# Two edge networks read their rows from one joined buffer, and the leaky slope becomes an absolute value plus a linear score

## The diff under test

Source and target rows now lie side by side in one buffer (`joined`, 64 words a row); the turns on PE read a quad straight from it, and DVE's copies in each turn go. The source rows of the third network are multiplied by their factor all at once ahead of the pass. The leaky slope max(z, 0.2 z) is taken as 0.6 z + 0.4 |z|: ACT writes 0.4 |z| from PSUM, and the attention-weighted sum of 0.6 z comes as two more columns of the product with `gw3` (34 instead of 32 wide); ACT copies these to a 33rd place of each head's row, with a weight of 1, ahead of the sum.

```diff
+RES = FEAT + HEADS
+        joined_words = sb("joined", [P, T * (HF + 1)])
+        src_wide = joined_words[:, 0:T * (FEAT + 1)].rearrange("p (t f) -> p t f", f=FEAT + 1)
+        A_sum = joined_words[:, T * (FEAT + 1):].rearrange("p (t f) -> p t f", f=FEAT)
+        joined = joined_words[:, T:].rearrange("p (t f) -> p t f", f=HF)
+        J_src, J_dst = joined[:, :, 0:FEAT], joined[:, :, FEAT:HF]
...
+        JOIN_PIECES = [(143, T), (71, 143), (34, 71), (15, 34), (5, 15), (0, 5)]
+        def window_place(layer, q):
+            return [WINDOW_ORDER[layer].index(w) for w, (first, width, _) in enumerate(WINDOWS)
+                    if first <= 4 * q < first + width][0] + 1
...
             def slope(q, slot):
                 act.wait_ge(a_mm, q + (1 + SLOTS))
                 act.wait_ge(a_used, q + 1)
-                nc.scalar.activation(leaky[:, slot], banks[2 + slot][:].rearrange("p (t g) -> p t g", t=4)
-                                     [:, :, HF:2 * HF], ACT.Copy, scale=NEG_SLOPE).then_inc(a_act, 1)
-
+                nc.scalar.activation(bent[:, slot, :, :, 0:FEAT], banks[2 + slot][:].rearrange(
+                    "p (t w h f) -> p t w h f", t=4, w=2, h=HEADS)[:, :, 1], ACT.Abs, scale=BENT)
                 act.wait_ge(res_mm, q + (1 + SLOTS))
-                nc.scalar.copy(A_dst[:, bass.ds(q * 4, 4), :], banks[4 + slot][:, 0:P].rearrange("p (t f) -> p t f", f=FEAT)
-                               ).then_inc(res_used, 1)
+                both = banks[4 + slot][:, 0:4 * RES].rearrange("p (t f) -> p t f", f=RES)
+                nc.scalar.copy(bent[:, slot, :, :, FEAT], both[:, :, FEAT:RES]).then_inc(a_act, 1)
+                nc.scalar.copy(A_dst[:, bass.ds(q * 4, 4), :], both[:, :, 0:FEAT]).then_inc(res_used, 1)
...
             def turn_cat(q, slot):
-                pe.wait_ge(e_cat, q + 1)
+                pe.wait_ge(e_cat, window_place(0, quad_of(q)))
                 pe.wait_ge(e_catT, q + 1)
                 for j in range(2):
-                    last = turn(banks[slot][:, j * P:(j + 1) * P],
-                                cat[:, slot, 2 * j:2 * j + 2, :].rearrange("p t f -> p (t f)"), P)
+                    t = 4 * quad_of(q) + 2 * j
+                    last = turn(banks[slot][:, j * P:(j + 1) * P], joined[:, t:t + 2, :].rearrange("p t f -> p (t f)"), P)
...
             def turn_cat3(q, slot):
-                pe.wait_ge(a_cat, q + 1)
+                pe.wait_ge(a_cat, window_place(1, q))
...
-                    last = turn(banks[slot][0:HF + 1, j * P:(j + 1) * P], cat3[:, slot, j, :], P)
+                    last = turn(banks[slot][0:HF, j * P:(j + 1) * P], joined[:, 4 * q + j, :], P)
...
             def project(q, slot):
...
-                    last = nc.tensor.matmul(banks[4 + slot][:, j * FEAT:(j + 1) * FEAT],
+                    last = nc.tensor.matmul(banks[4 + slot][:, j * RES:(j + 1) * RES],
                                             cat3_rows[:, slot, j * P:(j + 1) * P], gw3_rows[:], start=True, stop=True)
...
+            for a, b in JOIN_PIECES:
+                step(tt(J_src[:, a:b, :], A_src[:, a:b, :], bcast(r1[:, a:b], FEAT), ALU.mult))
+            spread(J_dst, A_dst, A_msg)
...
-            def bring_rows(turn, slot):
-                q = quad_of(turn)
-                v.wait_ge(e_turned, turn + 1)
-                v.tensor_copy(cat[:, slot, :, 32:64], quad(A_sum, q))
-                tt(cat[:, slot, :, 0:32], quad(A_src, q), bcast(r1[:, bass.ds(q * 4, 4)], FEAT), ALU.mult).then_inc(e_cat, 1)
...
-            def bring_both(q, slot):
-                v.wait_ge(a_turned, q + 1)
-                v.tensor_copy(cat3[:, slot, :, 0:32], quad(A_src, q))
-                v.tensor_copy(cat3[:, slot, :, 32:64], quad(A_sum, q)).then_inc(a_cat, 1)
 
             def score(q, slot):
...
-                done(tt(leaky[:, slot], banks[2 + slot][:].rearrange("p (t g) -> p t g", t=4)[:, :, HF:2 * HF],
-                        leaky[:, slot], ALU.max), a_leaky, q + 1)
-
                 en_rf = en_rf.rearrange("p t (h f) -> p t h f", h=HEADS)
+                weighed = bent[:, slot].rearrange("p t h f -> p t (h f)")
+                done(tt(weighed, weighed, mid(attn_words[:], 4), ALU.mult), a_weighed, q + 1)
                 total(quad_max[:, slot], en_rf, ALU.max)
-                done(tt(leaky[:, slot], leaky[:, slot], mid(attn_rep[:], 4), ALU.mult), a_weighed, q + 1)
-                tt(en_rf, en_rf, bcast(quad_max[:, slot], FEAT), ALU.subtract)
-                total(quad(pair_a, q), leaky[:, slot].rearrange("p t (h f) -> p t h f", h=HEADS)).then_inc(a_used, 1)
+                done(total(quad(pair_a, q), bent[:, slot]), a_leaky, q + 1)
+                tt(en_rf, en_rf, bcast(quad_max[:, slot], FEAT), ALU.subtract).then_inc(a_used, 1)
```

More of the change, by code:

```diff
@@ L30 @@
 NEG_SLOPE = 0.2
+LINEAR, BENT = (1 + NEG_SLOPE) / 2, (1 - NEG_SLOPE) / 2
+RES = FEAT + HEADS
 ENDS = 8
@@ L131, in gnn_kernel @@
         A_dst = sb("A_dst", [P, T, FEAT])
-        src_words = sb("A_src", [P, T * (FEAT + 1)])
-        src_wide = src_words[:].rearrange("p (t f) -> p t f", f=FEAT + 1)
+        joined_words = sb("joined", [P, T * (HF + 1)])
+        src_wide = joined_words[:, 0:T * (FEAT + 1)].rearrange("p (t f) -> p t f", f=FEAT + 1)
         A_src = src_wide[:, :, 0:FEAT]
-        A_sum = sb("A_sum", [P, T, FEAT])
+        A_sum = joined_words[:, T * (FEAT + 1):].rearrange("p (t f) -> p t f", f=FEAT)
+        joined = joined_words[:, T:].rearrange("p (t f) -> p t f", f=HF)
+        J_src, J_dst = joined[:, :, 0:FEAT], joined[:, :, FEAT:HF]
         def edge_rows(words, width):
@@ L225, in gnn_kernel @@
         gtmp = sb("gtmp", [HF + 1, HF])
-        attn_rep = sb("attn_rep", [P, HF])
+        attn_words = sb("attn_rep", [P, HF + HEADS])
+        attn_rep = attn_words[:].rearrange("p (h f) -> p h f", h=HEADS)
         gw1 = sb("gw1", [P, P])
-        gw3_rows = sb("gw3", [P, FEAT])
+        gw3_rows = sb("gw3", [P, RES])
         gw3 = gw3_rows[0:HF + 1, :]
@@ L380, in gnn_kernel @@
         cv = carver(work_flat)
-        cat = cv(P, SLOTS, 4, 2 * FEAT)
         catT, hidT2 = cv(P, SLOTS, PAIR), cv(P, SLOTS, PAIR)
@@ L393, in gnn_kernel @@
         cv = carver(tmp_flat)
-        cat3 = cv(P, SLOTS, 4, HF + 1)
         cat3_rows = cv(P, SLOTS, 4 * P)
-        catT3 = cat3_rows[0:HF + 1]
+        catT3 = cat3_rows[0:HF]
         rf = cv(P, SLOTS, 4, HF)
-        leaky = cv(P, SLOTS, 4, HF)
+        bent_words = cv(P, SLOTS * 4 * HEADS, FEAT + 1)
+        bent = bent_words.rearrange("p (s t h) f -> p s t h f", s=SLOTS, t=4)
         first_rows, msgT = cv(P, ENDS, HF), cv(P, GATHER_CHUNK * FEAT)
@@ L490, in window_count @@
             return 16 * sum(WINDOWS[w][2] for w in WINDOW_ORDER[layer][i % SLOTS:i + 1:SLOTS])
+        JOIN_PIECES = [(143, T), (71, 143), (34, 71), (15, 34), (5, 15), (0, 5)]
+        assert all(T + HF * a >= (FEAT + 1) * b for a, b in JOIN_PIECES[1:])
+        def window_place(layer, q):
+            return [WINDOW_ORDER[layer].index(w) for w, (first, width, _) in enumerate(WINDOWS)
+                    if first <= 4 * q < first + width][0] + 1
         STEPS = len(moves_of(*WINDOWS[1][1:])) + 1
@@ L599, in _ @@
                 (gtmp[HF:HF + 1, :], g_b2d.rearrange(row, a=1)),
-                (attn_rep[:], attn[0].rearrange("h f -> (h f)").partition_broadcast(P)),
+                (attn_rep[:, :, 0:FEAT], attn[0].partition_broadcast(P)),
                 (gb1[:], g_b1.partition_broadcast(P)),
@@ L929, in norm_steps, with norm @@
                 return square, take_root
-            def norm(of, scale=1.0 / FEAT, bias=eps_t):
-                in_turn(*norm_steps(of, scale=scale, bias=bias))
+            def norm(of, squares):
+                in_turn(*norm_steps(of, squares))
             def square_sources():
@@ L1086, in _ @@
             next_root(THREE_VAR / FEAT, three_eps)
-            norm(A_dst)
+            norm(A_dst, A_msg)
             for slot in range(SLOTS):
@@ L1145, in copy_turned3 @@
                 act.wait_ge(a_mm, q + 1)
-                nc.scalar.copy(catT3[:, slot, :], banks[slot][0:HF + 1, :]).then_inc(a_catT, 1)
+                nc.scalar.copy(catT3[:, slot, :], banks[slot][0:HF, :]).then_inc(a_catT, 1)
             def slope(q, slot):
@@ L1747, in _ @@
             step(v.memset(gw3_rows[:], 0.0))
-            tt(gw3[d, :], gw1[d, d], ident[d, d], ALU.add)
-            v.tensor_copy(gw3[HF:HF + 1, :], gb1[HF:HF + 1, :])
+            tt(gw3[d, 0:FEAT], gw1[d, d], ident[d, d], ALU.add)
+            v.tensor_copy(gw3[HF:HF + 1, 0:FEAT], gb1[HF:HF + 1, :])
+            v.memset(attn_rep[:, :, FEAT:], 1.0)
+            weights = diag[0:HF + 1, 0:HF].rearrange("p (h f) -> p h f", h=HEADS)
+            step(tt(weights, gw2[:, HF:2 * HF].rearrange("p (h f) -> p h f", h=HEADS),
+                    attn_rep[0:HF + 1, :, 0:FEAT], ALU.mult))
+            step(total(end_col[0:HF + 1, 0:HEADS], weights))
+            ts(gw3[:, FEAT:RES], end_col[0:HF + 1, 0:HEADS], LINEAR, ALU.mult)
```

(72 more changed lines are left out.)

## The program it belongs to

```python
# third layer (L2_gnn)
e_feat = concat([x[src], x[dst], edge_attr])
v = relu(e_feat @ W1 + b1) @ W2 + b2
x = layernorm(x + maximum(segment_max(v, dst), x))
# fourth layer (L3_gnn), H = 2 heads of F = 32
en, ev = (x @ W2s + b2s)[src], (x @ W2d + b2d)[dst]
e = sum(leaky_relu(en + ev, 0.2) * attn, axis=-1)
ee = exp(e - segment_max(e, dst)[dst])
alpha = ee / segment_sum(ee, dst)[dst]
msg = softmax(en * r_feat * alpha, axis=-1)
rst = (x + sum_over_heads(segment_sum(msg, dst))) @ W1 + b1
x = layernorm(x + rst)
```

## Baseline

| what | value |
|---|---|
| time, median of 3 runs | 1889.1 us (1876.86 to 1892.13) |
| the profiled execution: its time, its span | 1897.56 us, 1895.8 us |
| busy share: DVE, POOL, PE, ACT | 72%, 70%, 40%, 26% |
| chain that ended last, by engine | POOL 53%, issue 17%, DVE 17%, PE 5%, ACT 1% |
| of it, the output scatter (POOL, L899) | 10% |
| output scatters, mean of one | 196, 1127 ns |
| third network, 1230 to 1280 us: DVE, PE, ACT busy | 41.92, 31.65, 19.11 us of 50 |
| third network, 1280 to 1360 us: DVE, PE, ACT busy | 62.52, 46.70, 31.31 us of 80 |
| fourth network, 1480 to 1530 us: DVE, PE, ACT busy | 42.24, 32.22, 16.05 us of 50 |
| last stretch, 1680 to 1896 us: POOL, DVE busy | 165.85, 85.86 us of 216 |
| DVE idle before the fourth network's first product (L1503, 49 times) | 58.4 us, of it "issue" 42.2 |

### Its profile

One profiled execution on the slowest core, in us unless ns is written; L12 is line 12 of the kernel. 1 busy time (PEld: TensorE's weight loads), 2 busy tenths in 40 slices (PEclk: granted clock), 3 DMA queues, 4 the chain that ended last, 5 costly groups with the idle time before them and its releaser, 6 DMA issues.

```text
span 1895.8 us, 14642 instructions
## 1 busy us (share of the span) xinstructions
PE 749.8 (40%) x3676; PEld 562.4 (30%) x3676; DVE 1356.5 (72%) x2592; ACT 488.4 (26%) x1014; POOL 1334.6 (70%) x1923
## 2 busy tenths in 40 slices
PE   7913556521540005606425000565406565752230
PEld 3302222210220004506325000465305565752130
DVE  9965999967998645784655963588764889885710
ACT  7823211100111013413324200244201233433100
POOL 8878888888788876856787378830188806688786
PEclk9956887875775557857659555778656667675565
DMA  8167311111102002313213320000001100110000
GB/s 320 33 207 257 120 32 28 31 23 17 31 14 69 21 19 80 133 45 115 76 66 137 134 101 6 6 21 20 30 12 24 26 23 26 33 32 12 9 11 10
DMA packets 62559, 114.24 MB, mean 60 GB/s; under 512 B 26077, under 2 KB 47112, under 8 KB 61688
## 3 DMA queue, kind: packets, MB, share of 16 engines
q1 hardware_dynamic: 24304, 80.96, 11.8%
q0 software_dynamic: 32192, 12.76, 4.6%
q10 hardware_dynamic: 5960, 19.43, 2.8%
HBM read 60.87 MB, written 55.21 MB: 61 GB/s over the span
## 4 chain that ended last, share of the span: by engine, by line
POOL 53%; issue 17%; DVE 17%; PE 5%; another core or an unknown queue 4%; ACT 1%; DMA 1%; SPq 0%; POOLq 0%; ACTq 0%; DVEq 0%
POOL A_dst L764 12%; POOL A_src L764 12%; POOL out L899 10%; POOL gtmp L754 6%; POOL work L764 4%; POOL out_short L764 3%; POOL A_msg L841 3%; DVE work L1503 3%; DVE A_dst L1503 2%; PE bank L1254 2%; POOL A_msg L764 1%; DVE stat L1514 1%; DVE A_msg L2288 1%; PE bank L1367 1%
## 5 line engine op out<-in xcount | busy, mean ns | idle before, releaser
L754 POOL MEMSET gtmp<- 64x64 f32 x886 | 148.8, 168 | 256.7 <-DMA table<-A_dst 150.0
L1514 DVE TENSOR_REDUCE work<-work 128x80 f32<-128x1280 f32 (+3 forms) x147 | 205.3, 1431 | 85.1 <-issue 39.0
L764 POOL DMA_INDIRECT A_dst<-in_x,dst_i x196 | 224.9, 1147 | 57.4 <-POOL gtmp L754 42.3
L899 POOL DMA_INDIRECT out<-A_dst,out_i x196 | 220.8, 1127 | 59.9 <-issue 30.9
L1329 PE MATMUL bank<-w2fold,work 128*128 128x384 f32 x392 | 186.1, 621 | 172.2 <-DVE work L1503 147.3
L764 POOL DMA_INDIRECT A_src<-x_pos,A_tmp x140 | 146.1, 1044 | 40.5 <-POOL gtmp L754 28.2
L1254 PE MATMUL bank<-ident,work 128*128 128x128 f32 (+1 forms) x294 | 63.1, 326 | 268.3 <-ACTq L1014 139.6
L1329 PEld LDWEIGHTS bank<-w2fold,work 128*128 128x128 f32 x392 | 87.3, 240 | 270.4 <-issue 235.1
L1503 DVE TENSOR_TENSOR work<-bank,work 128x384 f32<-128x384 f32 (+1 forms) x294 | 154.2, 602 | 0.2
L1367 PE MATMUL bank<-nodes_w,small 128*128 128x128 f32 (+1 forms) x784 | 121.4, 314 | 71.6 <-ACT small L1025 41.1
L994 ACT ACTIVATE work<-A_tmp,b1col,w1col 65x256 f32<-65x256 f32 x98 | 58.8, 601 | 328.9 <-PE bank L1329 243.0
(11 more groups left out here) (396 smaller groups left out, 2367.4 us busy)
## 6 DMA issues: line engine op xcount, KB each, us to landing
work<-in_x SPq DMA_DIRECT2D x26, 960.0 KB
x_pos<-A_sum SPq DMA_DIRECT2D x13, 990.0 KB
out<-work ACTq DMA_DIRECT2D x13, 960.0 KB
A_tmp<-ew_turned_rows ACTq DMA_DIRECT2D x49, 130.0 KB
table<-A_dst SPq DMA_DIRECT2D x2, 3136.0 KB
edge_sums<-A_dst SPq DMA_DIRECT2D x2, 3136.0 KB
table<-A_dst SPq DMA_DIRECT2D x13, 448.0 KB
A_tmp<-in_edge_attr_2x SPq DMA_DIRECT2D x49, 112.0 KB
```

The costliest lines, as they stand in the source:

```text
L754: pool.memset(tile, 0.0).then_inc(cleared, 1)
L764: pool.indirect_dma_start(out=column(t), out_offset=None, in_=of, in_offset=bass.IndirectOffsetOnAxis(ap=idx[:, t:t + 1], axis=0), bounds_ ...
L899: pool.indirect_dma_start(out=out, out_offset=bass.IndirectOffsetOnAxis(ap=out_i[:, t:t + 1], axis=0), in_=A_dst[:, t, :], in_offset=None, ...
L1514: return v.tensor_reduce(out=o, in_=a, axis=AX, op=op)
```

## On the chip

Faster: a run takes 3.0% less time than it did.

The changed kernel takes 1831.8 us (median of 10 runs, 1818.1 to 1838.3) where the kernel before takes 1891.6 us (median of 10, 1872.4 to 1896.0): the ratio is 0.970 with a 95% interval of 0.966 to 0.974, 57 us less by this ratio and 60 us by the medians.

What follows compares the result with a forecast made beforehand. A chain was taken to bound the kernel: DVE through the third network, POOL's gathers, DVE and the PE-ACT loop to the fourth's first finished piece, POOL's scatters. 18 + 14 + 3 - 1 (small additions) = 34 us; 1889 becomes 1855, range 1828 to 1884.

Steps and rivals of the forecast that it cites:

- Third network, forecast 18 us: Third network: a 225 ns copy and a 285 ns product leave DVE in each of 49 turns, 25 us; 18 us gained.
- The scaling ahead of the pipeline: Third network: scaling the whole source array, seven 896-wide pieces of about 1.1 us, moves to where DVE waits for gathers.
- 14 + 3 us: Fourth network: 14 us from about 16 turns with DVE 95% busy, all removed time counting; 3 us from earlier turns.
- The 3 us of the early turns: Fourth network's earlier turns, DVE busy 23.48 of 50 us: copies leave the PE, ACT, DVE loop; 3 us gained despite score waits.
- The way to the other side: Fourth network: second product's 1.75 us plus some 0.27 us of ACT over 25 turns, 50 us lost, some 1905 us; slower: 0.09.
- The maximum, forecast as 0.415 us a turn: Fourth network: the maximum leaves DVE, 415 ns of the 0.89 us removed per turn; all counts while DVE is 95% busy.
- the later turns: Fourth network, turns after the first 25 to 32 of 49: hidden behind POOL's scatters, so no gain counted.

Runs made afterwards that it cites:

- second trace: Kernel before and changed kernel, each unchanged, traced again on the chip of later runs: 1870.7 us (one run) and 1816.4 us (ratio 0.970).
- the gaps: Kernel before, rows in their old place, DVE waiting for its own last scan after every 8 scans of a train: 1854.5 us, ratio 0.990.

## Looking back

### Why the prediction was right within its range, with one of two causes left out

The kernel got 60 us faster by the medians, from 1891.6 to 1831.8 us (57 us by the ratio, 0.970). Two causes made it: the copies that no longer stand between DVE and TensorE (33 us), and the new place of the rows, which frees two gathers of POOL that were blocked (19 to 25 us). The prediction had only the first. It forecast 1855 us, a gain of 34 us, with a range of 1828 to 1884 us. The range holds the time, 4 us above its lower end; as nothing in it was drawn up for the second cause, that is luck.

- **The larger cause: the copies in each turn.** With only the copies put back into the changed kernel, the ratio to the kernel before is 0.988 instead of 0.970: 33 us, give or take some 10. That is nearly the whole 34 us forecast, but not by the forecast's terms: about 9 us of it lie behind the first scatter, where none were forecast, and the two networks give less than their terms. The terms were sums of durations, 68.5 us over all turns, and DVE's busy time fell by only 40 us.
- **Third network, forecast 18 us.** With the copies back this stage is 15.7 us longer. Nearly right. The scaling ahead of the pipeline, forecast as seven pieces of 1.1 us, came as six of unequal width, 7.5 us in all.
- **Fourth network up to its first finished piece, forecast 14 + 3 us.** The stage is 12.5 us shorter than in the kernel before on the same chip (187.9 to 175.4). The size is three quarters of the forecast, and the reason given was wrong: it was said that DVE, 95% busy, is the limit there, so that all of its removed time counts. With the same copies left on DVE, but read by nobody, that stage is only 0.9 us longer than in the changed kernel, and the whole kernel 13 us instead of 33. The larger part of the gain is that TensorE no longer stands behind DVE's queue: its turns waited for DVE 20 times, 92.8 us in all, in the fourth network before, and 3 times, 42.7 us, after. A high busy share of one engine did not show which wait ends last.
- **The 3 us of the early turns.** From turn 0 to turn 6 the kernel before takes 24.1 us and the changed one 23.9 us on the same chip. No gain.
- **The way to the other side: the score waits for the second product, 1.75 us a turn.** DVE does wait for ACT's small copy ahead of its scores (35.3 of 44.4 us of idle time), but in the kernel before it idled there for 58.4 us. No cost of this wait shows: with the old slope put back, which drops it, the first turns got 1.6 us longer, not shorter.
- **The maximum, forecast as 0.415 us a turn.** No run shows a gain from it clear of noise. With the copies back, new slope and old slope take the same time (ratios 0.988 and 0.989); with the copies gone, the old slope has 0.974 against 0.970, and the intervals overlap. In that one trace the fourth network is 7.6 us longer up to the first scatter, at a granted clock of 0.59 against 0.65.
- **A gain put at nothing in the sum: the later turns, said to hide behind POOL's scatters.** They do not hide altogether. From the first scatter to the end it takes 319 us in the kernel before and 310 us in the changed one on the same chip, and 319 us again with the copies put back. Most of this is POOL's wait for the second finished piece, 6.6 us before and 0.9 us after.
- **The step that failed: the sum left out what the place of the rows does.** The prediction has no term for the new place of the rows. The kernel before, with nothing but its two row arrays moved into one buffer, takes 0.986 of its time: 25 us by the medians (1873.5 to 1848.3), 18.5 us by the spans of two traces (1869.0 to 1850.5). In the kernel before, two of POOL's gathers took 12.9 us each instead of 1.0, under two trains of back-to-back scans on DVE; its second trace has them under the same two trains, with 12.9 and 11.1 us; in no trace of a kernel with the rows in one buffer did any gather last over 7.3 us, and the gathers of 6 to 7 us that are left lie under single long products. That these gathers are the price, and not the address itself, the kernel with its rows in the old place and short waits in DVE's scan trains shows: no gather over 7.3 us, 19 us less.

The Trainium skill, on its page "SBUF — State Buffer", section "Who interferes with whom", says that a VectorE instruction with two inputs in SBUF contends with a GpSimd instruction that reads SBUF, for a pair of ports that is an exclusive lock. Its section "SBUF: two separate sides" says that whichever starts first has the pair for its whole instruction and the other is blocked, and, of VectorE's two-port modes, that a DMA issued by GpSimd then looks blocked because its descriptors cannot be written; for a product of two SBUF arrays the first section infers that descriptors are not held up. The trace agrees with the lock for single long instructions: in the changed kernel a gather of 6.52 us lies under a product of two SBUF arrays of 6.69 us, and ends 0.9 us after it. Whether it is the gather's reading of its indices or its descriptors that waits, no run here shows. For a train of short instructions the page does not say what the runs show: by its rule a gather would wait for the scan under way, 0.46 us each here (14.37 us for 31 scans), and in the kernel before two gathers waited for the rest of the train.

Two things stay open. Why POOL gets in between the scans with the rows in one place and not in the other was not tried further; the program differs in the address alone, and no trace shows how far the rows moved or whether other arrays moved with them. And the moved rows gained 25 us by the medians where the gaps gained 19 us; the intervals (20 to 32 us and 13 to 25 us) overlap.

### What to carry to other kernels

Where one engine makes small copies that feed another, don't count the copies' time alone: look at all that the first engine does ahead of them, because the second one waits for that too. Copies that nobody reads, on the same engine, tell the two costs apart. Before a change that moves arrays is costed, look for single instructions of POOL that are ten times longer than their median, and at what DVE runs over them; a short wait in a long train of DVE instructions costs tenths of a microsecond and gave 19 us here.

### What the runs showed of the hardware that was not expected

- The place of an array can decide whether POOL's gathers get in between DVE's back-to-back scans. Beside the scans into the one buffer all took 1.00 to 1.34 us. Under the same scans into the old place one or two got through (1.03 to 1.38 us) and the next was held to the end of the train, 11.1 to 12.9 us, in both traces of that kernel and both trains. The scans themselves take 14.34 and 14.37 us for 31.
- A third train of scans in the kernel before, with its input in `work` instead of `A_msg`, held up no gather but the one that had started under the product ahead of it, though its output lies in the old place too: the gathers beside it took 1.00 to 1.34 us in both traces. So the place of the output alone does not decide.
- The same kernel's turns differ from one trace to another: from turn 1 to turn 8 of the fourth network the kernel before took 50.7 us in its first trace and 30.1 us in its second, and the changed kernel 42.7 and 28.1 us. The granted clock of TensorE in these stretches, a mean of its two levels, was 0.61 and 0.60 of full speed in the first traces and 0.89 and 0.76 in the second. That is not all of it: with the copies back the same turns took 30.5 us at 0.61. The rest is not known.
